# Graph layer on one core: the bias of the self term added by VectorE at evacuation, one group later, in place of a matmul and a ScalarE copy

## The edit

The bias is no longer split into three bf16 parts at the start, and no product with a row of ones puts it into PSUM: the self products start their own sums. The bias is loaded into all 128 partitions, and `copy_self` moves from ScalarE to VectorE, where it adds the bias as it writes `h_f32`. Its place moves from pairs 7 and 11 of ScalarE's group g to behind batches 1 and 3 of VectorE's group g+1. The waits of TensorE on `self_copied` stay as they are.

```diff
@@ sync
-            sp.dma_start(bias_in[:, :], b_self.rearrange("(a d) -> a d", a=1).to_broadcast([3, D])).then_inc(bias_landed, 16)
...
+            sp.dma_start(bias_bc[:, :], b_self.rearrange("(a d) -> a d", a=1).to_broadcast([NP, D])).then_inc(bias_landed, 16)
@@ scalar
-            def copy_self(n):
-                t, k = self_batches[n]
-                act.wait_ge(self_mm, n + 1)
-                act.activation(h_f32[:, t:t + k, :], p_out[:, 0:k * D].rearrange("p (t d) -> p t d", d=D), ACT.Copy).then_inc(self_copied, 1)
...
-                    if 0 <= n < len(self_batches) and u in (7, 11):
-                        copy_self(n)
@@ vector
-            def split_bias():
-                v.wait_ge(bias_landed, 16)
-                own(v.tensor_copy(bias_1[:, :], bias_in[:, :]))
...
-                last.then_inc(bias_ready, 1)
...
             first_stats(1)
-            split_bias()
...
+            def copy_self(n):
+                t, k = self_batches[n]
+                v.wait_ge(self_mm, n + 1)
+                if n == 0:
+                    v.wait_ge(bias_landed, 16)
+                v.tensor_tensor(h_f32[:, t:t + k, :], p_out[:, 0:k * D].rearrange("p (t d) -> p t d", d=D),
+                                bias_bc[:, :].unsqueeze(1).to_broadcast([NP, k, D]), ALU.add).then_inc(self_copied, 1)
...
+                    n = 2 * (g - 1 - SELF_FROM) + b // 3
+                    if b in (1, 3) and 0 <= n < len(self_batches):
+                        copy_self(n)
                     if b == min(2, batches - 1):
                         scan_deg(g)
@@ tensor
             def self_of(n):
                 t, k = self_batches[n]
                 pe.wait_ge(ht_ready, n + 1)
-                if n == 0:
-                    pe.wait_ge(bias_ready, 1)
-                pe.matmul(p_out[:, 0:k * D], ones_bf[:, :], bias_3[:, 0:k, :].rearrange("p k d -> p (k d)"), start=True, stop=False, skip_group_check=True)
                 for j in range(k):
-                    mm = pe.matmul(p_out[:, j * D:(j + 1) * D], h_t[:, n % 2, j, :], ws_t[:, :], start=False, stop=True, skip_group_check=True)
+                    mm = pe.matmul(p_out[:, j * D:(j + 1) * D], h_t[:, n % 2, j, :], ws_t[:, :], start=True, stop=True)
                 mm.then_inc(self_mm, 1)
```

More of the change, by code:

```diff
@@ L141, in build_layer @@
     beta_bc = sb("beta_bc", [NP, D], F32)
+    bias_bc = sb("bias_bc", [NP, D], F32)
     zero_row = sb("zero_row", [NP, D], F32)
@@ L158, in build_layer @@
     iota_high = sb("iota_high", [EC, HIGH, 2], F16)
[L159 to L166, removed]
     iota_cell = sb("iota_cell", [EC, MC], F16)
@@ L222, in build_layer @@
     bias_landed = sem("bias_landed")
-    bias_ready = sem("bias_ready")
     packed_dst = sem("packed_dst")
@@ L398, in _ @@
             nc.gpsimd.iota(iota_high[:, :, :], [[1, HIGH], [0, 2]], base=0, channel_multiplier=0, allow_small_or_imprecise_dtypes=True).then_inc(iotas, 1)
-            nc.gpsimd.iota(bias_m[:, :], [[-1, 3]], base=0, channel_multiplier=1, allow_small_or_imprecise_dtypes=True).then_inc(iotas, 1)
             nc.gpsimd.iota(cell_src[:, :].rearrange("p (t r) -> p t r", r=WIN), [[1, NT], [SLOT_STEP, WIN]], base=SLOT_STEP, channel_multiplier=0, allow_small_or_imprecise_dtypes=True).then_inc(iotas, 1)
@@ L657, in _ @@
             v.memset(packed_end, 0.0).then_inc(rows_padded, 1)
-            v.wait_ge(iotas, 8)
+            v.wait_ge(iotas, 7)
             v.tensor_copy(iota_k[:, :], iota_g[:, :])
@@ L668, in _ @@
             v.memset(ones[:, :], 1.0)
-            v.memset(ones_bf[:, :], 1.0)
             v.memset(slot_max[:, :], WIN + 1.0)
```

## The computation

```python
h = maximum(layernorm(x), 0)
msg = einsum('ed,fd->ef', h[src], W_msg)
agg = segment_sum(msg, dst) / maximum(deg, 1)[:, None]
out = einsum('nd,fd->nf', h, W_self) + b_self + agg      # self term + bias + messages
out = relu(out)
out = (out - mean(out)) * rsqrt(var(out) + 1e-5) * gamma + beta
x = x + out
```

## The kernel as it stood

| What | Value |
|---|---|
| median of 3 runs (lowest, highest) | 809.79 us (808.57, 810.03) |
| the profiled execution: time, span | 809.62 us, 807.8 us |
| granted TensorE clock, mean | 0.965 |
| busy: PE, DVE, ACT, POOL | 712.4, 716.0, 603.2, 180.4 us |
| chain that ended last, by engine | PE 50%, DVE 32%, ACT 11%, issue 5%, DMA 1% |
| 150 to 260 us: busy PE, DVE, ACT | 110.00, 96.82, 85.50 us |
| 260 to 370 us: busy PE, DVE, ACT | 110.00, 95.73, 85.80 us |
| 560 to 750 us: busy PE, DVE, ACT | 185.31, 187.16, 155.54 us |
| one `oh_pairs`, one `oh_cell` (DVE, mean) | 807 ns, 1164 ns |

### One profiled run, no edit

The page is one execution under the profiler, slowest core; times in us unless marked ns, Lnnn a source line. Parts: engine busy times, 40 slices in busy tenths (PEclk is TensorE's granted clock), DMA queues, the critical chain, the costliest instruction groups (busy, mean ns, idle before and its releaser), DMA issues.

```text
span 807.8 us, 21924 instructions
## 1 busy us (share of the span) xinstructions
PE 712.4 (88%) x9331; PEld 651.1 (81%) x9331; DVE 716.0 (89%) x1222; ACT 603.2 (75%) x859; POOL 180.4 (22%) x94
## 2 busy tenths in 40 slices
PE   1233599999999999999999999999999999999991
PEld 1132499999999999999999898888989988989881
DVE  6894599888888888889999999999999999999946
ACT  4477477777777777777788887878878878888741
POOL 1110012333333333332232211222123122120010
PEclk9975699999999999999999999999999999999996
DMA  8580000000000000000010110101010101001002
GB/s 221 145 250 0 8 7 12 12 12 12 15 12 13 13 13 13 13 13 21 13 31 26 34 40 15 39 18 41 14 40 22 40 14 45 27 28 32 21 11 69
DMA packets 30939, 28.82 MB, mean 36 GB/s; under 512 B 2428, under 2 KB 28013, under 8 KB 30601
## 3 DMA queue, kind: packets, MB, share of 16 engines
q1 hardware_dynamic: 26974, 17.91, 7.8%
q0 software_dynamic: 3840, 9.22, 4.0%
q10 hardware_dynamic: 30, 0.30, 0.2%
HBM read 15.50 MB, written 13.56 MB: 36 GB/s over the span
## 4 chain that ended last, share of the span: by engine, by line
PE 50%; DVE 32%; ACT 11%; issue 5%; DMA 1%; SPq 0%; POOLq 0%; DVEq 0%
PE p_main L1021 27%; PE p_cnt L1011 16%; DVE oh_cell L877 10%; ACT slab L586 6%; DVE oh_pairs L874 5%; DVE low_oh L862 5%; DVE high_oh L860 3%; DVE stats L635 2%; PE p_misc L1061 2%; ACT o_in L503 2%; PE p_main L1042 1%; ACT tabs L457 1%; DVE mv L638 1%; DVE sums L840 1%; DMA h_f<-in_dst 1%
## 5 line engine op out<-in xcount | busy, mean ns | idle before, releaser
L586 ACT ACTIVATE slab<-p_cnt 128x980 f16<-128x980 f32 x473 | 464.2, 990 | 162.2 <-PE p_cnt L1011 156.4
L1021 PE MATMUL p_main<-slab,h_hi 128*128 128x240 f16 (+1 forms) x1960 | 424.7, 265 | 0.8 <-ACT rows L513 0.8
L1021 PE MATMUL p_main<-slab,h_lo 128*128 128x240 f16 (+1 forms) x1960 | 424.4, 265 | 0.0
L1011 PE MATMUL p_cnt<-oh_cell,oh_pairs 125*128 125x98 f16 x4730 | 291.5, 210 | 52.6 <-DVE oh_cell L877 51.9
L1011 PEld LDWEIGHTS p_cnt<-oh_cell,oh_pairs 125*128 125x128 fp8e4 x4730 | 256.9, 99 | 68.9 <-DVE oh_cell L877 61.4
L877 DVE TENSOR_TENSOR oh_cell<-iota_cell,tabs 125x1960 f16<-125x1960 f16 (+1 forms) x237 | 276.0, 1164 | 0.0
L1021 PEld LDWEIGHTS p_main<-slab,h_hi 128*128 128x128 f16 x1960 | 191.3, 98 | 9.6 <-issue 1.0
L1021 PEld LDWEIGHTS p_main<-slab,h_lo 128*128 128x128 f16 x1960 | 191.2, 98 | 8.4
L874 DVE TENSOR_TENSOR oh_pairs<-high_oh,low_oh 125x1280 uint16<-125x1280 uint16 (+1 forms) x237 | 191.3, 807 | 0.0
L407 POOL DMA_INDIRECT edge_rows<-chunk_rows,chunk_of x38 | 117.9, 3103 | 289.0 <-ACT tabs L457 242.9
L415 POOL DMA_INDIRECT agg_rows<-rows,row_of x40 | 58.1, 1453 | 306.8 <-ACT rows L513 306.8
(11 more groups left out here) (149 smaller groups left out, 374.0 us busy)
## 6 DMA issues: line engine op xcount, KB each, us to landing
agg_rows<-zero_row SPq DMA_DIRECT2D x1, 3072.0 KB
x_f<-in_x SPq DMA_DIRECT2D x4, 640.0 KB, 11.2
o_in<-agg_rows SPq DMA_DIRECT2D x10, 256.0 KB, 2.9
out<-o_in SPq DMA_DIRECT2D x10, 256.0 KB, 3.2
chunk_rows<-slab SPq DMA_DIRECT2D x1, 1956.2 KB
same_win<-cont_rows SPq DMA_DIRECT2D x1, 1200.0 KB, 6.6
h_f<-in_dst SPq DMA_DIRECT2D x1, 781.2 KB
slab<-in_src SPq DMA_DIRECT2D x2, 390.6 KB
```

Source lines behind the costliest of these rows:

```text
L586: act.activation(slab[:, par, :, u * PS * WIN:(u + 1) * PS * WIN].rearrange("p t (b c) -> p b t c", b=2), p_cnt[:, u % 2, :, 0:US * MC].re ...
L1011: mm = pe.matmul(o, oh_part[:, r, k, :], oh_cell[:, r, k, :].rearrange("p (t r) -> p t r", r=WIN), start=(s == 0), stop=(s == US - 1), ski ...
L1021: mm = pe.matmul(p_main[:, par, 0:cols], (h_hi, h_lo)[part][:, a, :], slab[:, par, a, 0:cols], start=(m == 0), stop=(m == 2 * NT - 1))
```

## Forecast, written ahead of the run

TensorE and VectorE waiting for each other in turn were to bound groups 3 to 14: 15.4 + 9.0 = 24.4 us per cycle, about 66 us; with 2.8 us in group 15 and 1 us saved, +67 us: 877 us, range 866 to 893.

## On the chip

Slower: a run takes 15.0% more time than it did.

The kernel after takes 930.95 us (median of 4 runs, 930.46 to 931.41), against 809.29 us before, measured beside it: 121.7 us more, a ratio of 1.1503 (95% interval 1.1483 to 1.1523). The predicted 877 us and its range, 866 to 893 us, were too low: the direction was right, the size was not.

What follows compares the result with a forecast made beforehand.

Steps and rivals of the forecast that it cites:

- The main cause: Groups 3 to 14: late copies hold TensorE's pair 8 transposes about 5.8 us; cycle 24.4 us against 18.84, about 66 us.
- The additions: VectorE, 25 additions of 256 columns at about 0.41 us; two per group, 0.8 us, fit its 2.42 us of idle time.
- What is removed: TensorE's bias product, about 0.2 us, 25 times, 5 us in all; the ScalarE copy is off the path.
- Nothing came back behind the self term's stretch: After the stretch: nothing later gives time back, as VectorE is nearly full there.
- the 1 us that was counted: Start of the kernel: splitting the bias took VectorE 2.4 us, of which 1 us was counted as saved.
- Hides inside that cycle: Pair 2: table transposes' wait for the copy behind VectorE's fourth batch is hidden, showing only in group 15, about 2.8 us.
- If the granted clock falls after the stalls, it is more: TensorE's clock after the new holds: a fall would add to the +67 us; no size given.
- The sum: Whole kernel: +67 us, from about 66 us over twelve groups, about 2.8 us in group 15, less 1 us at the start.

## Review

### Why the prediction was right about the direction and wrong about the size

**The main cause: right.** The prediction said that the place of the copies, not their work, decides: TensorE's transposes in pair 8 wait for a copy that VectorE now makes one group later, and VectorE in turn waits for TensorE at its next scan. With the same additions placed where TensorE does not wait for them, one directly behind `deg_max` of its own group and the other behind batch 1 of the next, the kernel took 801.75 us against 930.95 us. So the late placement is worth 129.2 us, and with the copies in time the change is a gain of 7.8 us over the 809.57 us measured beside that run. TensorE's holds in the trace of the kernel after are twelve of about 4.4 us in pair 8 and twelve of 2.77 us in pair 2. The hold in pair 8 had been put at 5.8 us; with the one in pair 2 taken away it was 5.2 us.

**The additions: right.** They were put at 0.41 us each and took 0.42, two per group, and VectorE's idle time of 2.42 us per group had room for them: 1.22 us of it was left when they were placed in time.

**What is removed: about right.** The bias product was put at 0.2 us; with the copies in time a group took 18.31 us in place of 18.84, so it was 0.27. Nothing came back behind the self term's stretch, as forecast: 434.9 us in both kernels. At the start VectorE began its first group's tables at 31.63 us instead of 32.65, the 1 us that was counted.

**"Hides inside that cycle": wrong for about half of the hold.** The prediction took the wait in pair 2 as hidden behind the one in pair 8, and as visible only in the last group, at 2.8 us. It comes through in every group: the hold in pair 2 keeps TensorE 2.77 us at the front of the loop, so the degree transposes in pair 6 come later, and VectorE, which needs them for `deg_max` before it can start the next group's tables, waits. The chain that ended last in the kernel after, an excerpt (start us, length us, what), goes through both holds:

```profile
239.56 0.21 PE p_degs L1009 x2
...
242.05 0.35 DVE h_f L777
...
242.53 0.24 PE p_misc L973
...
250.35 0.16 PE p_degs L1014
...
250.54 0.04 DVE deg_max L825
...
257.88 0.34 DVE h_f L777
...
258.27 0.69 PE p_misc L1030 x2
```

It crosses between the engines four times in a group: the degree counts release VectorE's scan, VectorE's copy releases the table transposes, TensorE's degree transposes release `deg_max`, and the next copy releases the transposes of h. With the holds filled with other products, and so at full clock, the loop from one scan of VectorE to the next took 25.65 us, where the prediction summed 24.4, and VectorE waited 1.37 us before `deg_max`. With the hold in pair 8 alone it did not wait there at all. So at full clock about half of the 2.77 us came through. That is 1.25 us in each of eleven groups, about 14 us. From VectorE's scan of group 3 to that of group 16 the run with the holds filled was 82.0 us longer than before (325.3, from 128.15 to 453.48, against 243.4): 4.3 us in the first group, 6.82 in each of the next eleven, and 2.7 in the last, where the 2.8 was right. The prediction had about 69 for the same stretch. Taken apart, each with its part of the lower clock, the hold in pair 2 alone cost 44.4 us (846.16 against 801.75) and the one in pair 8 alone 90.5 us (892.29); both together cost 129.2.

**"If the granted clock falls after the stalls, it is more": left out of the sum, and the largest miss.** The prediction named this and put it at nothing. Behind the holds TensorE ran at half clock (granted 0.50 from 228 to 231 us, mean 0.85 over 150 to 350 us), and the segments that it then worked were on the loop. With the holds filled with products that nothing needs, the clock stayed at 1.00 and the kernel took 891.35 us, 39.6 us less than the kernel after, though TensorE did more. That is inside the predicted 866 to 893 us, near its upper end, so the clock is the term that took the time out of the range. The Trainium skill, "TensorE: Matmul & The Clock Gate", section "HAM oscillation — how this bites in real kernels", tells of a kernel whose waits drop the clock so that each next burst of products starts at half rate again; the trace agrees, with products of 0.41 us behind the hold and 0.27 us later in the same group. The trace of before had a clue: from 74 to 110 us, where TensorE was busy 22.4 of 36 us, the granted clock was 0.70.

**The sum.** Of 121.7 us, 39.6 are the half clock, and 82.1 are the loop of holds at full clock. About 14 of these are the part that was taken as hidden, and the other 68 are near the 67 us that the prediction summed.

### What to carry to other kernels

Moving an evacuation to another engine moves its place in that engine's order; before counting its work, follow the semaphore it raises to every wait that the diff leaves as it was, and date both ends on one timeline. If two engines then wait for each other in one round, walk the whole round once more with each hold put in, as a hold early in the round delays what the other engine needs later: here a hold of 2.77 us that was counted as hidden came through by about half at full clock. And price TensorE's work behind a new hold at the clock that the trace shows after its other idle stretches: here that was a third of the loss.

### What the runs showed of the hardware that was not expected

- Behind holds of 2.77 us the clock fell in some groups and not in others. In the run with only the pair 2 hold left, the clock was 0.61 and 0.53 in the two stages from 149 to 153 us, behind a hold of 2.78 us that ended at 149.47 us, and 1.00 behind a hold of 2.77 us that ended at 194.94 us. The two groups took 22.7 and 21.12 us. Why the one and not the other, these runs do not show.
- Work that nothing needs made the kernel faster: with 744 more products of 240 columns in TensorE's idle time it took 891.35 us in place of 930.95, 39.6 us less.
